# Degree sums on TensorE and a last edge stage without GpSimd, in a four-layer graph network

### What is the reference?

```python
# first layer
degree = jnp.sum(adj, axis=2)
d_norm = 1.0 / jnp.sqrt(degree + 1e-08)
adj_norm = d_norm[:, :, None] * adj * d_norm[:, None, :]
x = x + jnp.einsum('bnm,bmd->bnd', adj_norm, h) @ W + b
...
# last layer
p = jnp.einsum('bnd,do->bno', h, W1 - W2)
q = jnp.einsum('bnd,do->bno', h, W2)
pre = p[:, :, None, :] + q[:, None, :, :] + b
x = x + jnp.max(jax.nn.relu(pre) * adj[..., None], axis=2)
```

### What does the change do?

In the first stage the row sums become matmuls of the stored transpose with a column of ones, and the check for negative entries becomes a ReLU of minus adj by ScalarE, summed by TensorE. In the first layer ScalarE scales the matmul's result by the root and VectorE adds it to x plus bias in one instruction. In the last edge stage only Q is split into three parts; the remainders are made in PSUM by TensorE (identity times R, minus identity times the rounded part) and rounded by ScalarE. P goes in as float32. x is added in PSUM by TensorE and copied out by ScalarE. GpSimd has no work left in that stage.

```diff
 def ranks(t):                                            # VectorE, first stage
-    nc.vector.reduce_sum(DEG[:, bass.ds(t * GB, GB)], by4(ADJ[r4]), AX.X)
-    nc.vector.tensor_reduce(MINA[:, bass.ds(t * GB, GB)], by4(ADJ[r4]), AX.X, ALU.min)
+    if t % 4 == 0 and t:
+        degrees(t // 4 - 1)
+def degrees(k):
+    cols = slice(k * 4 * GB, (k + 1) * 4 * GB)
+    dve.wait_ge(s_sum, (k + 1) * 4)
+    nc.vector.tensor_scalar(DEG[:, cols], bank(3 + k % 2 * 4)[:, cols], DEG_EPS, None, ALU.add)
 def store(t):                                            # ScalarE
+    nc.scalar.activation(BELOW[t % 2], ADJ[t % 4], ACT.Relu, scale=-1.0)
+def sums(t):                                             # TensorE
+    mm(bank(2), onesb[:, :], BELOW[t % 2], start=(t == 0), stop=True)
+    for q in range(GB):
+        last = mm(bank(3 + t // 4 % 2 * 4)[:, t * GB + q:t * GB + q + 1],
+                  AT[:, t * GC + q * N:t * GC + (q + 1) * N], ones[:, 0:1], start=True, stop=True)
...
 def layer0(t, u):                                        # VectorE, first layer
-    for q in range(GB):
-        last = nc.vector.scalar_tensor_tensor(X..., bank(2 + (1 - u))..., DEG..., XB[1 - u]..., ALU.mult, ALU.add)
+    nc.vector.tensor_tensor(X[:, gsl(h)], XS[1 - u], XB[1 - u], ALU.add)
 def layer0(t, u):                                        # ScalarE, behind its copy into TB
+    e = t - 3
+    act.wait_ge(s_p2[2], due(e + 1))
+    act.wait_ge(s_p2[3], due(e - 1))
+    for q in range(GB):
+        last = nc.scalar.activation(XS[1 - u]..., bank(2 + (1 - u))..., ACT.Copy, scale=DEG...)
...
 # last edge stage, GpSimd
-    nc.gpsimd.tensor_tensor(REM, YR[:, :, gsl(T + 1)], PARTS[1 - v][:, 0], ALU.subtract)
-    nc.gpsimd.tensor_tensor(PARTS[1 - v][:, 2], REM, PARTS[1 - v][:, 1], ALU.subtract)
 # VectorE
-    if q == 5 and active(T - 1, G):
-        nc.vector.tensor_tensor(FM[1 - v], YT[1 - v], bank(6), ALU.max)
-    if q == 0 and active(T - 2, G):
-        nc.vector.tensor_tensor(x, x, bank(7), ALU.add)
+    if q == 0 and active(T - 2, G):
+        nc.vector.tensor_tensor(FM[v], YT[v], bank(6), ALU.max)
 # ScalarE
-    nc.scalar.copy(PARTS[1 - v][:, 0], YR[:, :, gsl(T + 1)])
-    nc.scalar.copy(PARTS[1 - v][:, 1], REM)
-    nc.scalar.copy(PTLB[v], PTL[v])
+    nc.scalar.copy(QPARTS[1 - v][:, 0], R[:, gsl(T + 1)])            # q == 0
+    nc.scalar.copy(QPARTS[1 - v][:, 1], bank(6))                     # q == 2
+    nc.scalar.copy(OUT[v], bank(7))                                  # q == 2
+    nc.scalar.copy(QPARTS[1 - v][:, 2], bank(6))                     # q == 4
 # TensorE
-    for w in range(3):
-        mm(z, g4(PARTS[v][:, w, 0, :], b), by_slot(PTLB..., 1, NL), ...)    # bfloat16, q == 6
+    mm(z, g4(PSRC[v], b), by_slot(PTL..., 1, NL), ...)                      # float32
+    if q == 1 and active(T - 2, G):
+        mm(bank(7), ident[:, :], X[:, gsl(T - 2)], start=True, stop=True)
+        for b in range(GB):
+            last = mm(g4(bank(7), b), g4(FM[v], b), ident[:, :], start=False, stop=True)
+    if q == 1 and active(T + 1, G):
+        mm(bank(6), ident[:, :], R[:, gsl(T + 1)], start=True, stop=True)
+        mm(bank(6), lessb[:, :], QPARTS[1 - v][:, 0], start=False, stop=True)
+    if q == 3 and active(T + 1, G):
+        mm(bank(6), lessb[:, :], QPARTS[1 - v][:, 1], start=False, stop=True)
+        for b in range(GB):
+            last = nc.tensor.transpose(g4(bank(7), b), g4(PSRC[1 - v], b), ident[:, :])
-    # q == 4: twelve bfloat16 matmuls that transpose the parts of P
-    # q == 6: four transposes of FM
```

More of the change, by code:

```diff
@@ L160, in build @@
         onesb = sb("onesb", [128, 128], BF16)
+        lessb = sb("lessb", [128, 128], BF16)
         PREMAX = sb("PREMAX", [128, 1])
@@ L167, in build @@
         IOTAC = sb("IOTAC", [128, VG])
-        MINA = sb("MINA", [128, B])
         CHK = sb("CHK", [128, 8])
@@ L218, in build @@
         s_prep = sem("prep_dve")
+        s_sum = sem("adj_summed")
         s_wt = sem("weights_transposed")
@@ L228, in build @@
         s_hu = sem("h_used")
-        s_p2 = [sem(f"l0_{n}") for n in ("support", "support_copied", "out", "x", "xb")]
+        s_p2 = [sem(f"l0_{n}") for n in ("support", "support_copied", "out", "x", "xb", "scaled")]
         s_p3 = [sem(f"l1in_{n}") for n in ("t", "tc", "rf", "rfc")]
@@ L250, in build @@
         s_vm = [sem(f"maps_stored{k}") for k in range(4)]
-        s_l3 = {n: sem(f"l3_{n}") for n in ("c1", "r1", "c2", "c3", "ptl", "pt", "ptc", "seed", "spread", "rep", "z", "mul", "run", "half", "fold", "vt", "vtc", "un", "max", "tr", "x")}
-        s_o3 = [sem("l3_one_hots0"), sem("l3_one_hots1")]
-        s_gl = {"adj": s_o3[0], "cap": s_l3["half"], "pick": s_l3["mul"], "q": s_l3["z"], "pre": s_l3["un"],
+        s_l3 = {n: sem(f"l3_{n}") for n in ("c1", "r1", "c2", "c3", "ps", "pt", "ptc", "seed", "spread", "rep", "z", "mul", "run", "half", "fold", "vt", "vtc", "un", "max", "tr", "x")}
+        s_gl = {"adj": s_l3["ps"], "cap": s_l3["half"], "pick": s_l3["mul"], "q": s_l3["z"], "pre": s_l3["un"],
                 "acc": s_l3["fold"], "x": s_l3["x"]}
@@ L263, in build @@
         ADJ = [c(GC) for _ in range(4)]
+        BELOW = [c(GC // 2, BF16) for _ in range(2)]
         SUMW2 = c(1)
@@ L272, in build @@
         XB = [c(GC), c(GC)]
+        XS = [c(GC), c(GC)]
         UB = [c(GC), c(GC)]
@@ L328, in build @@
         c(EDGES_END)
-        PARTS = [c(3 * EC // 2, BF16).rearrange("p (k w n) -> p k w n", k=3, w=2) for _ in range(2)]
-        REM = c(EC).rearrange("p (w n) -> p w n", w=2)
+        QPARTS = [c(3 * GC // 2, BF16).rearrange("p (k n) -> p k n", k=3) for _ in range(2)]
+        PSRC = [c(GC), c(GC)]
+        OUT = [c(GC), c(GC)]
         PTL = [c(N), c(N)]
-        PTLB = [c(N // 2, BF16) for _ in range(2)]
         YT = [c(GC), c(GC)]
@@ L407, in load_adj @@
                     return
-                sp.wait_ge(s_deg, due(t * 2 - 6))
+                sp.wait_ge(s_deg, due(t - 3))
                 sp.wait_ge(s_tp, due(t - 3))
@@ L459, in batch @@
                       .then_inc(s_bt[v], 16)
-            batch(0, 0, 18)
+            batch(0, 0, 19)
             def load_parts(T, q, w):
@@ L474, in loads @@
                     sp.wait_ge(s_l1["un"], due(T))
-                    batch(T + 1, 1 - v, 18)
+                    batch(T + 1, 1 - v, 19)
                 T, q, n = edge_step(m, k + 3, 4)
@@ L524, in _, with load_p @@
             with sp.Else():
+                def load_p(T, v):
+                    sp.dma_start(PSRC[v], Y[:, gsl(T)]).then_inc(s_l3["ps"], 16)
                 def batch3(T, v):
@@ L531, in batch3 @@
                           .then_inc(s_bt[v], 16)
-                sp.wait_ge(s_gp, 20)
-                batch3(0, 0)
+                load_p(0, 0)
+                sp.wait_ge(s_gp, 21)
                 def loads3(m, k):
@@ L542, in loads3 @@
                         sp.wait_ge(s_l3["z"], due(n - 1))
[L543 to L546, removed]
+                        sp.dma_start(OHB[u], ones_at[bass.ds(n, 1), :, :].rearrange("a p e -> (a p) e")).then_inc(s_oh[u], 16)
+                    if q == 1 and active(T + 1, G):
+                        sp.wait_ge(s_l3["ps"], T * 16 + 16)
+                        sp.sem_inc(s_passed, 1)
+                        load_p(T + 1, 1 - v)
+                    if q == 1 and active(T, G):
+                        sp.wait_ge(s_l3["un"], due(T - 1))
+                        batch3(T, v)
                     if q == 4 and active(T - 2, G):
@@ L623, in _, with root @@
             pool.wait_ge(s_gp, 16)
+            nc.gpsimd.tensor_scalar(lessb[:, :], identb[:, :], -1.0, None, ALU.mult).then_inc(s_gp, 1)
+            def root(k):
+                part = DEG[:, k * 4 * GB:(k + 1) * 4 * GB]
+                pool.wait_ge(s_prep, k + 1)
+                nc.gpsimd.tensor_tensor(part, part, MINUS_HALF[:, 0:4 * GB], ALU.pow)
             def roots(t):
[L626 to L629, removed]
+                if t % 4 == 0 and t:
+                    root(t // 4 - 1)
             prepared(roots, lists)
+            root(G // 4 - 1)
             pool.drain().then_inc(s_phase, 1)
@@ L757, in _ @@
                 nc.gpsimd.memset(BD[1], 0.0).then_inc(s_gp, 1)
[L759 to L770, removed]
             pool.drain().then_inc(s_phase, 1)
@@ L779, in ranks @@
             def ranks(t):
[L780 to L787, removed]
+                if t % 4 == 0 and t:
+                    degrees(t // 4 - 1)
+            def degrees(k):
+                cols = slice(k * 4 * GB, (k + 1) * 4 * GB)
+                dve.wait_ge(s_sum, (k + 1) * 4)
+                nc.vector.tensor_scalar(DEG[:, cols], bank(3 + k % 2 * 4)[:, cols], DEG_EPS, None, ALU.add).then_inc(s_prep, 1)
             def lists(b):
@@ L837, in _ @@
             prepared(ranks, lists)
+            degrees(G // 4 - 1)
+            nc.vector.reduce_max(CHK[:, 3:4], bank(2), AX.X).then_inc(s_prep, 1)
```

(115 more changed lines are left out.)

41 lines of the change are left out of this document (18 added, 23 removed).

### Where does the old version spend its time?

How to read it: one execution, slowest core, us unless ns; L and a number is a source line. 1 busy time by engine, 2 the same in 40 slices (tenths; PEclk the granted TensorE clock), 3 DMA queues, 4 the chain that set the end, 5 groups by cost and what they waited for, 6 DMA issues and landing times. The chain is left out here.

```text
span 1448.8 us, 22439 instructions
## 1 busy us (share of the span) xinstructions
PE 1167.5 (81%) x5132; PEld 578.5 (40%) x5132; DVE 1092.7 (75%) x2078; ACT 898.0 (62%) x1340; POOL 758.2 (52%) x796
## 2 busy tenths in 40 slices
PE   3556465999999999999997769997666777777776
PEld 2345453333333333333332447443542333333333
DVE  5799774788888888888885766233535999999997
ACT  2344456677777777777773457332656777767674
POOL 3477664688788878888875422366222221221220
PEclk9577777999999999999998979999797999999998
DMA  8311112455444444545551000000002333333332
GB/s 225 85 47 40 54 40 97 158 175 169 173 177 163 176 176 164 179 171 166 178 170 47 0 1 1 0 0 0 1 19 64 105 109 102 104 115 95 109 111 75
DMA packets 102642, 146.30 MB, mean 101 GB/s; under 512 B 18404, under 2 KB 57512, under 8 KB 102568
## 3 DMA queue, kind: packets, MB, share of 16 engines
q1 hardware_dynamic: 99592, 140.92, 30.2%
q10 hardware_dynamic: 2976, 4.59, 1.1%
HBM read 107.29 MB, written 38.17 MB: 100 GB/s over the span
## 5 line engine op out<-in xcount | busy, mean ns | idle before, releaser
L1543 PE MATMUL PS<-WORK,WT 128*128 128x512 f32 x448 | 220.9, 616 | 0.2 <-DVE WORK L952 0.2
L1725 PE MATMUL PS<-WORK 128*128 128x512 bf16 x576 | 144.0, 387 | 85.0 <-ACT PS L1389 82.8
L952 DVE SCALAR_TENSOR_TENSOR WORK<-PS,COLB,WORK 128x1024 f32<-128x1024 f32 x112 | 143.8, 1284 | 83.3 <-PE PS L1543 82.4
L1266 ACT ACTIVATE WORK<-PS,COLB 128x1024 f32<-128x1024 f32 x112 | 124.7, 1114 | 130.2 <-PE PS L1568 130.2
L687 POOL TENSOR_TENSOR WORK<-WORK 128x512 f32<-128x512 f32 x112 | 142.1, 1269 | 88.9 <-DVE WORK L952 88.9
L1125 DVE SCALAR_TENSOR_TENSOR WORK<-PS,WORK 128x1024 f32<-128x1024 f32 x112 | 136.9, 1223 | 35.0 <-PE PS L1725 23.6
L1226 ACT ACTIVATE WORK<-X,STAT 128x128 f32<-128x128 f32 (+1 forms) x256 | 105.5, 485 | 76.7 <-DVE STAT L881 75.8
L957 DVE TENSOR_TENSOR WORK<-PS,WORK 128x1024 f32<-128x1024 f32 x112 | 137.2, 1225 | 13.1 <-PE PS L1554 1.6
L1389 ACT COPY PS<-WORK 128x1024 f32<-128x1024 f32 x96 | 97.7, 1018 | 73.9 <-DVE WORK L1125 72.3
L766 POOL TENSOR_TENSOR WORK<-YR,WORK 128x1024 f32<-128x1024 bf16 (+1 forms) x16 | 34.1, 2130 | 208.7 <-ACT WORK L1399 208.7
L1554 PE MATMUL PS<-WORK 128*128 128x512 bf16 x576 | 141.5, 382 | 0.0
(11 more groups left out here) (221 smaller groups left out, 2323.2 us busy)
## 6 DMA issues: line engine op xcount, KB each, us to landing
WORK<-neighbour_squares SPq DMA_DIRECT2D x112, 512.0 KB, 3.8
one_hots<-WORK SPq DMA_DIRECT2D x112, 256.0 KB, 2.9
WORK<-one_hots SPq DMA_DIRECT2D x112, 256.0 KB, 2.6
WORK<-adj_dram SPq DMA_DIRECT2D x32, 256.0 KB, 3.0
WORK<-neighbour_parts SPq DMA_DIRECT2D x448, 3.0 KB
out_dram<-X SPq DMA_DIRECT2D x16, 256.0 KB, 2.8
late_maps<-WORK SPq DMA_DIRECT2D x16, 192.0 KB
WORK<-late_maps SPq DMA_DIRECT2D x32, 64.0 KB, 1.9
```

Of the source, the lines that this page charges most:

```text
L952: nc.vector.scalar_tensor_tensor(M[w], bank(3, 2), b2c, GS, ALU.add, ALU.mult).then_inc(s_l1["prod"], 1)
L1266: nc.scalar.activation(SP[w], bank(1, 2).rearrange("p (g e) -> p g e", g=2), ACT.Exp, bias=b1c)\
L1543: last = mm(bank(3 + g), WT[:, W2, :], SP[w][:, g, :], start=True, stop=True)
L1725: last = mm(bank(2 * u + g), g4(PARTS[v][:, w, 1, :], (q // 3) * 2 + g), OHB[u][:, g * GC:(g + 1) * GC], start=False, stop=True, skip_grou ...
```

### How long did it take before?

| what | value |
|---|---|
| median of 3 runs | 1445.9 us (1445.71 to 1449.53) |
| the profiled execution's own time | 1450.57 us |
| span of its trace | 1448.8 us |
| busy in the span: TensorE, VectorE, ScalarE, GpSimd | 1167.5, 1092.7, 898.0, 758.2 us |
| last edge stage, 1200 to 1300 us: the same four | 74.3, 94.7, 73.7, 23.1 us; granted clock 1.00 |
| row sums and row minima of adj on VectorE, 32 in all | 10.9 and 10.8 us, 0.68 us each |
| DMA share of the first 20 us, and of the next 20 | 0.99, 0.64 |
| VectorE busy at 20 to 40, 40 to 60, 120 to 140 us | 18.9, 13.8, 18.7 of 20 us |

### What was predicted before the run?

The prediction took VectorE to bound the last edge stage, busy 94.7 of 100 us. Gains of 29 + 3 + 11 less 8 us make 35 us, giving 1411 us, with 1392 to 1428 us holding it 8 times in 10.

### Did it help?

The edit cost 5.8% of the run time.

The changed kernel takes 1528.4 us in the median (1526.0 to 1535.2) against 1445.8: the ratio is 1.0575, with a 95% interval of 1.0536 to 1.0614. It is slower by 83 us where 35 us of gain were forecast.

The account below looks back on a forecast made before the run.

Parts of the forecast that it names:

- VectorE's relief: Last edge stage: without GpSimd's subtractions and the addition of x, VectorE sheds 43 us, from about 20.5 to 17.8 a group.
- I expect 19.5 us a group against 21.3: 29 us: Last edge stage: the pace of a group of four graphs falls from 21.3 to 19.5 us, gaining 29 us.
- TensorE's added work: Last edge stage: float32 sums with R and x and float32 spreading of P add about 2.5 us a group, near 18.
- the heavy step: Last edge stage: the one step holding most of TensorE's added work; VectorE will wait 1 to 2 us behind it.
- The stage's start: Start of the last edge stage: a gain of 3 us besides the 29 us from its groups.
- I count 11 us: First stage: VectorE sheds 21.7 us of reductions, but loads of adj and x hold the first half; 11 us gained.
- the scaling by ScalarE in the first layer: First layer: VectorE's addition waits for ScalarE's scaling, the chain grows about 0.5 us a group, 8 us given back.
- The rival named for slower: TensorE limits the last stage at 22 us a group and the first layer loses 20 us: 1460 us; slower, chance 0.03.

### Why was the prediction wrong?

The forecast was 1411 us (1392 to 1428), from gains of 29, 3 and 11 us and a loss of 8; the kernel takes 1528 us.

**The main cause of the measured outcome.** SyncE, which issues all loads of the last stage, takes them in program order and stands at a wait until it is met. In the changed kernel two of its waits end late: the five batch loads (maps for the last step of a group) wait for TensorE's unfolding of a group's folded column, the store of the output for ScalarE's copy of it (12.1 and 18.4 us in 250). Behind them stand the radii (edge weights) and one-hots (which pick the rows of Q) that the next steps need, and TensorE waited 23.3 and 12.9 us for these. With the batch loads issued two steps later and the store one step later, and nothing else changed, TensorE waits for neither and 54 of the 83 us come back (1528.4 to 1474.1 us). That is the whole loss of the last stage, which takes 370 us of the trace then, 427 in the changed kernel and 373 before. The batch loads alone account for 32 of the 54 us. The store's wait is new: before the change SyncE had none there. The batch's is not: before, SyncE waited 10.4 us for the unfolding and the radii came 2.7 us after the first batch load as well, but TensorE was then held by seeds that waited for VectorE. That VectorE's relief laid this delay bare is read from the traces; no run shows it alone.

**The second cause, in series with it.** The two float32 matmuls with the identity (x, and R for the remainder) stand between two steps' gathers of rows of Q. Left out, they give 28 us, and together with the moved loads 74 us, where the single gains make 82. Since they nearly add, the two lie in one chain. With both gone the last stage takes 350 us, 23 less than before the change; 32 were forecast.

**What was right: VectorE's relief.** The forecast read the halving maximum's median of 693 ns against its longest of 2503 as VectorE standing under GpSimd's subtractions. After, all 32 take 691 to 694 ns, and the running maxima 1225 instead of 1339. VectorE's busy time a group fell from 19.5 us (94.7% of 20.6) to 16.6 (79.6% of 20.8, with the loads moved), 2.9 us where 2.7 were forecast. The Trainium skill, on the page SBUF — State Buffer, section "Who interferes with whom", says that a VectorE instruction with two SBUF inputs contends with a GpSimd instruction that reads SBUF; the trace agrees. But relief of the full engine is worth only what the next limit allows.

**The step that failed, in the last stage: "I expect 19.5 us a group against 21.3: 29 us".** The size of TensorE's added work was about right: about 18 us a group were forecast, and it is 18.2 with the loads moved (87.4% of 20.8). What was wrong is the wait. The forecast had VectorE wait 1 to 2 us a group behind the heavy step; it stands idle for 8.3 us a group in the changed kernel (a third of 24.6) and for 4.2 with the loads moved (a fifth of 20.8). The sum had only engines in it and left out the queue of SyncE, although the change moved the batch loads from the last step of a group to the second, the unfolding from the fifth to the last, and made the store wait for ScalarE. The pace became 24.6 us a group. With the loads moved out of the way it is 20.8, and with the two sums out as well 19.6. The base was off too: before it was 20.6, not 21.3. Even with the queue mended, the last stage's pace only equals the old one.

**The stage's start** was underrated: from the last bias addition to the first multiplication it takes 10.8 us instead of 20.6, 10 us less where 3 were expected.

**The step that failed in the first stage: "I count 11 us" of gain.** The loss is 13 us (1515.5 us with the reductions back on VectorE). Taking 21.7 us off VectorE was priced, the bill for TensorE was not: 1.71 us a group of four graphs for four sums of one column, each with its own float32 weight load, and 0.63 for the check. TensorE is busy all of the 20 us from 20 to 40, 9.9 of them before the change, and VectorE waits 32.0 us for the sums.

**Right in kind, too small: the scaling by ScalarE in the first layer.** The forecast let the addition wait for it, for 8 us in all. It costs 20 us by the runs and 18 by the traces. VectorE waits 27.6 us for the scaled result in 16 groups, 3.2 at the longest, where it waited 4.0 us for the matmul before. And the new addition takes 1.17 us, not the forecast 0.68. Its two inputs both lie in SBUF now, and GpSimd adds the bias to x at the same time, from 121.51 to 122.78 us, while the addition runs from 122.15; the last two additions, with no GpSimd instruction beside them, take 0.69. The old form, with an input in PSUM, took 343 ns for a quarter, 1.37 us a group, so the addition is still 0.2 us shorter than what it replaced and the waits are what costs. The 0.49 us above the forecast look like the interference that the change removed from the last stage; no run tests that alone.

**The rival named for slower** gave 1460 us, with TensorE as the limit at 22 us a group and 20 us lost in the first layer. The outcome has that sign, and the 20 us of the first layer came as named. But TensorE was never full in the last stage: it is busy 80 of 100 us in the changed kernel and 87 once the loads come in time.

### What carries over to other kernels?

When a diff moves a transfer, or moves what a transfer waits for, write down for each queue what the issue behind it must wait for, just as for an engine: here the DMA engines were a third busy (0.32 to 0.33), and the order of issue cost 54 us. Freeing the full engine is worth the distance to the next limit only, so look for the chain that will take over before counting the gain: a delay that costs nothing behind a full engine is still there when that engine has room. And a product with a single column on TensorE is not cheap for being narrow: four of them, in float32 with a weight load of 128 by 128 for each pass, took 1.71 us, more than the 1.09 us of four float32 transposes of 128 columns in the same group.

### What did the runs show of the hardware?

The granted clock fell in the changed kernel, which has the late transfers: 0.91 from 1200 to 1300 us, against 1.00 in the kernel with the loads moved, where TensorE is busier (87.4 us against 80.4). From 1343 to 1355 us of the changed kernel:

```profile
1343.00:1346.00 3.00, 1.67 (x8) 0.56 (x8) 2.45 (x2) 2.82 (x4) 0.00 (x0) 1.00 0.58 175
1346.00:1350.00 4.00, 4.00 (x16) 2.51 (x16) 3.57 (x4) 1.93 (x2) 0.00 (x0) 0.58 0.23 67
1350.00:1355.00 5.00, 3.73 (x20) 1.77 (x17) 3.30 (x5) 2.20 (x3) 0.00 (x0) 1.00 0.34 105
```

TensorE had been busy 1.67 of 3 us, with a wait of 1.33 us for one-hots among it; in the next stretch, of 4 us, the granted clock is 0.58, close to the 1.2 GHz level, and then 1.00 again. The first float32 pair of the spread took 1.06 us in the low stretch and 0.60 at full clock. So the late transfers also cost some clock. How much of the 54 us that is was not measured apart. An estimate of the most it can be: TensorE's busy time for the same work is 19.8 us a group in the changed kernel (80.4% of 24.6) and 18.2 with the loads moved, which makes 25 us in 16 groups if all of it lies in the chain. The 28 us of the two float32 sums may hold a little of the same, since the clock is 0.95 without them.
